# Blocks of Wv*Wo, Wv's pieces and the fold's first stage in a fused attention and feed-forward kernel: fewer blocks by DRAM, more slots, other places for sums and stores

### Which function is being tuned?

```python
# per batch row: x [2048, 2048]; RANK 64, 16 heads of 128, H = 8192
xn = layernorm(x)
qf, kf = xn @ Wq.T, xn @ Wk.T                    # Wq, Wk [64, 2048]
attn = softmax(qf @ kf.T)                        # every head's weights are 1: one matrix for all heads
att_out = (attn @ (xn @ Wv.T)) @ Wo.T            # heads side by side: [2048, 2048]
hidden = fwht(silu(xn @ W1.T) * (xn @ W3.T))     # W1, W3 [8192, 2048]; orthogonal Hadamard transform
out = x + att_out + hidden @ W2.T                # W2 [2048, 8192]
```

### What does the change do?

Of the right half's seven blocks of Wv*Wo, the four with numbers 0, 1, 2 and 6 go through DRAM; blocks 2, 4 and 5 of the second set of products (`pos` 2, 5, 6) are made again by DVE out of loaded ones (`b_sums_again`), and DVE's piecewise sums fall from five to two. The store of A number 3 is issued 14 instead of 9 products behind its score. Wv's pieces for the first four column tiles have four slots instead of two, and the loads wait for no slot. A fold step that runs right behind a unit's sixth product (`pos` 5) gets its two sums in the same unit instead of the next. The stores of `t1ev` are issued by SP instead of ACT. `...` marks what is left out.

```diff
@@ -31,6 +31,7 @@
 ROW_MAX, EXPONENT, ROW_SUM, ROW_SCALE, A_SUMS, A_STORE = 0, 2, 4, 5, 7, 9
+A_STORE_LATE = 14
@@ -214,10 +216,10 @@
     wob = [at("wob0", 128, DT * 1024, BF16), at("wob1", 168, DT * 1024, BF16)]
-    wvab = at("wvab", 160, 8 * 512, BF16)
+    wvab = at("wvab", 160, 16 * 512, BF16)
...
     wbl = at("wbl", 212, 2 * 512, BF16)
-    wbh = at("wbh", 184, 5 * 512, BF16)
+    wbh = at("wbh", 184, 2 * 512, BF16)
@@ -302,7 +304,7 @@
     for _f, _at in enumerate(first_end):
-        t1_store_at[min(7 * u + pos + 2 for u in range(NU) for pos, late in ((1, -2), (3, 2), (5, 4))
+        t1_store_at[min(7 * u + pos + 2 for u in range(NU) for pos, late in ((1, -2), (3, 2), (5, 5))
@@ -394,14 +396,14 @@
             def store_wb(j):
-                eng.wait_ge(wbs_done, 5 * (j + 1))
+                eng.wait_ge(wbs_done, 2 * (j + 1))
...
                     eng.dma_start(out=wb_rows[:, :, j, :],
-                                  in_=bs[:, 4096 * (j % 2):4096 * (j % 2) + 7 * 512].rearrange("p (i x) -> p i x", i=7)
+                                  in_=bs[:, 4096 * (j % 2):4096 * (j % 2) + 4 * 512].rearrange("p (i x) -> p i x", i=4)
...
                     eng.dma_start(out=wb_rows[:, 0:2, j, :], in_=blocks(wbl)).then_inc(wb_out[j % 2], 16)
-                    eng.dma_start(out=wb_rows[:, 2:7, j, :], in_=blocks(wbh)).then_inc(wb_out[j % 2], 16)
+                    eng.dma_start(out=wb_rows[:, 2:4, j, :], in_=blocks(wbh)).then_inc(wb_out[j % 2], 16)
@@ -416,10 +418,10 @@
             eng.wait_ge(wb_out[1], 16 * 5)
-            for pos in range(7):
+            for i, pos in enumerate((0, 1, 3, 4)):
...
                 eng.dma_start(out=bsum(UB[pos]).rearrange("p (d x) -> p d x", d=8),
-                              in_=s_wb[UB[pos]]).then_inc(wb_in[pos], 16)
+                              in_=s_wb[(0, 1, 3, 2)[i]]).then_inc(wb_in[i], 16)
@@ -431,6 +433,14 @@
                               ).then_inc(t1_in[n % 3], 16)
+
+            def store_t1(i):
+                eng.wait_ge(ev1, 2 * i + 2)
+                t, c = divmod(i, 2)
+                for h in range(2):
+                    eng.dma_start(out=s_t1[:, c, h, :, t, :],
+                                  in_=cols(t1ev, i % 2, 2048)[64 * h:64 * h + 64, :].rearrange("p (e y) -> p e y", e=2)
+                                  ).then_inc(t1_out[i % 2], 16)
@@ -480,6 +490,8 @@
                         store_hid(u // 2 - 1)
+                    for f in t1_store_at[7 * u + pos]:
+                        store_t1(f)
@@ -524,9 +536,7 @@
                     i = k // 2
-                    if i >= 2:
-                        eng.wait_ge(wva_done, 4 * (i - 1))
-                    eng.dma_start(out=cols(wvab, i % 2, 2048), in_=wva[i]).then_inc(wva_in[i % 2], 16)
+                    eng.dma_start(out=cols(wvab, i, 2048), in_=wva[i]).then_inc(wva_in[i], 16)
@@ -639,15 +649,11 @@
                 if j < 7:
-                    v = [bs[:, 4096 * (j % 2) + 512 * i:4096 * (j % 2) + 512 * (i + 1)] for i in range(7)]
+                    v = [bs[:, 4096 * (j % 2) + 512 * i:4096 * (j % 2) + 512 * (i + 1)] for i in range(4)]
                 else:
-                    v = [cols(wbl, i, 512) for i in range(2)] + [cols(wbh, i, 512) for i in range(5)]
-                eng.tensor_tensor(out=v[4], in0=v[0], in1=v[1], op=ALU.subtract).then_inc(wbs_done, 1)
-                eng.tensor_tensor(out=v[5], in0=v[3], in1=v[6], op=ALU.subtract).then_inc(wbs_done, 1)
-                eng.tensor_tensor(out=v[2], in0=v[0], in1=v[6], op=ALU.add).then_inc(wbs_done, 1)
-                eng.wait_ge(wbs_done, 5 * j + 2)
-                eng.tensor_tensor(out=v[1], in0=v[1], in1=v[6], op=ALU.add).then_inc(wbs_done, 1)
-                eng.tensor_tensor(out=v[3], in0=v[0], in1=v[3], op=ALU.add).then_inc(wbs_done, 1)
+                    v = [cols(wbl, i, 512) for i in range(2)] + [cols(wbh, i, 512) for i in range(2)]
+                eng.tensor_tensor(out=v[1], in0=v[1], in1=v[3], op=ALU.add).then_inc(wbs_done, 1)
+                eng.tensor_tensor(out=v[2], in0=v[0], in1=v[2], op=ALU.add).then_inc(wbs_done, 1)
@@ -782,6 +788,17 @@
+            def b_sums_again(pos):
+                eng.wait_ge(u_full, uf(7, pos))
+                p0, p1, op, first, second = {2: (bsum(0), bsum(6), ALU.add, 0, 2),
+                                             5: (bsum(2), bsum(1), ALU.subtract, 0, 1),
+                                             6: (bsum(3), bsum(2), ALU.subtract, 3, 2)}[pos]
+                eng.wait_ge(wb_in[first], 16)
+                eng.wait_ge(wb_in[second], 16)
+                if pos > 2:
+                    eng.wait_ge(bs2_done, 1)
+                eng.tensor_tensor(out=bsum(UB[pos]), in0=p0, in1=p1, op=op).then_inc(bs2_done, 1)
+
@@ -801,6 +818,8 @@
                 g, pos = divmod(q, 7)
+                if g == 7 and pos == 6:
+                    b_sums_again(2)
@@ -812,6 +831,8 @@
                     a_sums(SCORE.index(q - A_SUMS) // 2)
+                if g == 8 and pos in (2, 3):
+                    b_sums_again(pos + 3)
@@ -848,7 +869,7 @@
                 nonlocal summed, first
-                while first < NB and first_end[first] <= 7 * u + {0: -9, 1: -2, 3: 2, 5: 4}[pos]:
+                while first < NB and first_end[first] <= 7 * u + {0: -9, 1: -2, 3: 2, 5: 5}[pos]:
@@ -1124,14 +1145,14 @@
                 elif j == 7:
-                    dst = blocks(wbh)[:, 1:5:3, :] if e else blocks(wbl)
+                    dst = blocks(wbh) if e else blocks(wbl)
...
                     slot = bs[:, 4096 * (j % 2):4096 * (j % 2 + 1)].rearrange("p (i x) -> p i x", x=512)
-                    dst = slot[:, 3:7:3, :] if e else slot[:, 0:2, :]
+                    dst = slot[:, 2:4, :] if e else slot[:, 0:2, :]
@@ -1219,8 +1240,9 @@
                     scale_rows(SCORE.index(q - ROW_SCALE))
-                if q - A_STORE in SCORE and SCORE.index(q - A_STORE) % 2 == 1:
-                    store_a(SCORE.index(q - A_STORE) // 2)
+                for j in range(8):
+                    if q == SCORE[2 * j + 1] + (A_STORE_LATE if j == 3 else A_STORE):
+                        store_a(j)
@@ -1441,8 +1453,10 @@
                     eng.wait_ge(xs_done, 20)
-                if g == 8:
-                    eng.wait_ge(wb_in[pos], 16)
+                if g == 8 and pos in (0, 1, 3, 4):
+                    eng.wait_ge(wb_in[(0, 1, 3, 4).index(pos)], 16)
+                if g == 8 and pos in (2, 5, 6):
+                    eng.wait_ge(bs2_done, (2, 5, 6).index(pos) + 1)
@@ -1473,13 +1487,13 @@
                 else:
-                    eng.wait_ge(wva_in[(k // 4) % 2], 16 * ((k // 4) // 2 + (k // 4) % 2))
+                    eng.wait_ge(wva_in[k // 4], 16)
...
                 for dt in range(4):
-                    mm = wvo_mm(0, dt, wvab[:, (k % 8) * 512 + dt * 128:(k % 8) * 512 + (dt + 1) * 128], k,
+                    mm = wvo_mm(0, dt, wvab[:, k * 512 + dt * 128:k * 512 + (dt + 1) * 128], k,
```

More of the change, by code:

```diff
@@ L129, in build_program @@
     s_ws = nc.dram_tensor("s_ws", [7, 128, 2, 4 * KS, 512], BF16, kind="Internal").ap()
-    s_wb = nc.dram_tensor("s_wb", [7, 128, 8, 512], BF16, kind="Internal").ap()
+    s_wb = nc.dram_tensor("s_wb", [4, 128, 8, 512], BF16, kind="Internal").ap()
     wb_rows = s_wb.rearrange("i p d x -> p i d x")
@@ L144, in build_program @@
     wo_in = [sem(f"wo_in{i}") for i in range(DT // 2)]
-    wva_in = [sem(f"wva_in{i}") for i in range(2)]
+    wva_in = [sem(f"wva_in{i}") for i in range(4)]
     wv_in = [sem(f"wv_in{i}") for i in range(3)]
@@ L151, in build_program @@
     wb_out = [sem("wb_out0"), sem("wb_out1")]
-    wb_in = [sem(f"wb_in{i}") for i in range(7)]
+    wb_in = [sem(f"wb_in{i}") for i in range(4)]
+    bs2_done = sem("bs2_done")
     u_full, ucopy, ucomb, uc21, sc_exp = sem("u_full"), sem("ucopy"), sem("ucomb"), sem("uc21"), sem("sc_exp")
@@ L1283, in evict_second @@
                                    scale=float((-2.0 if h else 2.0) / np.sqrt(H))).then_inc(ev2, 1)
[L1285 to L1291, removed]
             def store_ws(n):
@@ L1306, in fold_evicts @@
                     store_ws(n)
-                for f in t1_store_at[7 * u + pos]:
-                    store_t1(f)
             for u in range(NU):
```

### Where does the old version spend its time?

The page is one execution under the profiler, slowest core; times in us unless marked ns, Lnnn a source line. Parts: engine busy times, 40 slices in busy tenths (PEclk is TensorE's granted clock), DMA queues, the critical chain, the costliest instruction groups (busy, mean ns, idle before and its releaser), DMA issues.

```text
span 2969.4 us, 42455 instructions; the slowest of 8 cores (2957.3 to 2969.4 us)
## 1 busy us (share of the span) xinstructions
PE 2906.8 (98%) x14638; PEld 1302.0 (44%) x14928; DVE 1958.2 (66%) x2526; ACT 780.9 (26%) x981; POOL 116.3 (4%) x211
## 2 busy tenths in 40 slices
PE   7999989999999999999999999999999999999999
PEld 3454434444444444444444444444444444444444
DVE  1355765777777776766767676767647666676875
ACT  1353542222222222224344334343110000000000
POOL 1100000000000000000000000000000000000000
PEclk9999999999999999999999999999999999999999
DMA  9993468999999888758778787876786876767774
GB/s 184 204 223 91 147 225 182 180 173 167 171 164 176 161 174 160 154 150 183 202 200 201 185 210 187 215 187 167 197 241 187 225 201 192 233 199 200 220 234 140
DMA packets 302894, 555.97 MB, mean 187 GB/s; under 512 B 74336, under 2 KB 210528, under 8 KB 276960
## 3 DMA queue, kind: packets, MB, share of 16 engines
q1 hardware_dynamic: 165200, 271.68, 31.3%
q0 software_dynamic: 29808, 142.10, 30.8%
q10 hardware_dynamic: 107680, 139.48, 14.8%
HBM read 459.33 MB, written 204.47 MB: 224 GB/s over the span
## 4 chain that ended last, share of the span: by engine, by line
PE 94%; DMA 3%; issue 1%; DVE 1%; ACT 0%; DVEq 0%; ACTq 0%; SPq 0%; POOLq 0%
PE ps L1584 49%; PE ps L1634 28%; PE ps L1390 7%; PE ps L1464 6%; PE ps L1533 1%; PE ps L1522 1%; DMA t1b<-s_t 1%; DMA bs<-s_wb 1%; DMA s_t<-t1ev 1%; DMA wvb<-wvb_ 1%; PE ps L1502 0%; PE ps L1410 0%; DMA wof<-wo 0%; DMA wvab<-wva 0%; DVE t1ev L844 0%
## 5 line engine op out<-in xcount | busy, mean ns | idle before, releaser
L1584 PE MATMUL ps<-xq,wset 128*128 128x512 bf16 x4996 | 1143.8, 379 | 12.9 <-issue 4.3
L1584 PEld LDWEIGHTS ps<-xq,wset 128*128 128x128 bf16 x5120 | 493.8, 98 | 614.4 <-issue 30.8
L1634 PE MATMUL ps<-bt,at 128*128 128x512 bf16 x2194 | 490.3, 379 | 2.4
L1584 PE MATMUL ps<-xq,raw 128*128 128x512 bf16 x2006 | 479.5, 380 | 4.3 <-issue 2.9
L1634 PE MATMUL ps<-bt,st 128*128 128x512 bf16 x1647 | 370.1, 379 | 1.7
L1634 PEld LDWEIGHTS ps<-bt,at 128*128 128x128 bf16 x2240 | 219.2, 98 | 264.3
L1584 PEld LDWEIGHTS ps<-xq,raw 128*128 128x128 bf16 x2048 | 197.1, 98 | 246.8 <-issue 16.0
L1634 PEld LDWEIGHTS ps<-bt,st 128*128 128x128 bf16 x1680 | 164.3, 98 | 198.5 <-issue 0.7
L1464 PE MATMUL ps<-bs,xq 128*128 128x512 bf16 x877 | 197.3, 381 | 8.7 <-DMA bs<-s_wb 7.2
L1390 PE MATMUL ps<-wob,wvb 128*128 128x512 bf16 x873 | 194.9, 379 | 2.6 <-DMA wvb<-wvb_ 1.2
L1329 ACT ACTIVATE ps<-ps 128x1024 f32<-128x1024 f32 x28 | 28.2, 1008 | 533.8 <-PE ps L1634 533.8
(11 more groups left out here) (131 smaller groups left out, 2460.0 us busy)
## 6 DMA issues: line engine op xcount, KB each, us to landing
bt<-s_ws SPq DMA_DIRECT2D x56, 1280.0 KB, 9.7
raw<-w POOLq DMA_DIRECT2D x64, 1024.0 KB, 11.8
s_hs<-hid SPq DMA_DIRECT2D x64, 896.0 KB, 8.2
s_ws<-wsb ACTq DMA_DIRECT2D x64, 896.0 KB, 6.2
at<-s_hs SPq DMA_DIRECT2D x56, 1024.0 KB, 7.4
w2b<-w POOLq DMA_DIRECT2D x64, 512.0 KB, 12.7
s_t<-t1ev ACTq DMA_DIRECT2D x128, 256.0 KB, 9.7
t1b<-s_t SPq DMA_DIRECT2D x128, 256.0 KB, 6.1
```

Of the source, the lines that this page charges most:

```text
L1584: mm = eng.matmul(bank(ubank(u, pos)), lhs[:, c * 1024 + d * 128:c * 1024 + (d + 1) * 128], xq[:, XBLK[i] * 8192 + d * 1024 + q * 512:XBLK ...
L1634: mm = eng.matmul(into[:, t * 512:(t + 1) * 512], lhs[:, k, t * 128:(t + 1) * 128], cols(rhs, k, 512), start=(k == 0 and pos < 2), stop=(k ...
```

### How fast was the old version?

| | |
|---|---|
| median of 3 runs | 2970.77 us (2965.21 to 3173.76) |
| profiled execution | 2970.93 us, span 2969.4 us on the slowest core (core 0) |
| spans of the eight cores | 2957.3 to 2969.4 us, granted TensorE clock 0.998 to 0.999 of full speed |
| TensorE matmul busy (PE) | 2906.8 us, 98% of the span |
| VectorE (DVE) / ScalarE (ACT) busy | 1958.2 us, 66% / 780.9 us, 26% |
| DMA | 555.97 MB, mean 187 GB/s |

### What was expected?

TensorE was taken to bound the kernel, busy 2906.8 of 2969.4 us, so only its waits could be won: 2970.8 - 4 (blocks) - 2 (Wv's pieces) - 2 (fold) = 2962.8, said as 2963 us, range 2955 to 2973.

### Did it help?

The kernel needs nearly the same time, 0.23% more.

The kernel after takes 1.0023 of the kernel before, 95% interval [1.0013, 1.0033], so it is slower by about 7 us. So in these two executions the best core became faster and the slowest slower.

A forecast was written before the change was run, and what follows sets the result against it.

The forecast's parts named there:

- TensorE's waits are all that can be won: Whole kernel: TensorE busy 2906.8 of 2969.4 us, its arithmetic untouched; waits in reach total 18.0 us, 0.6%, the ceiling.
- the first stage, 6 us forecast: Blocks of Wv*Wo and Wv's pieces: fewer loads and four slots were to win 4 and 2 us.
- 4 us for the blocks: Wait for Wv*Wo's blocks coming back: four loads for seven win 4 of 7.2 us, 3 given back for DVE's sums.
- 2 us for Wv's pieces: Wait for Wv's pieces: four slots let loads be issued earlier, DMA engines nearly full, so 2 of 4.2 us won.
- about half: Stretch of the block loads: with four loads and A's store moved behind them, traffic falls by about half.
- the fold's term: In the fold, earlier sums and stores issued by an idle queue should win 2 of 6.6 us.
- The 6.6 us: Fold waits in reach: 4.0 us for DVE's t1ev, perhaps 2.6 us behind a long wait for a store; 2 to be won.
- The 2.6 us behind a store: TensorE's wait behind one long wait for a store of t1ev, counted as perhaps in reach, 2.6 us.
- The strongest way to a slower kernel: DVE's three sums and the fold's 2 x 1.2 us delay combinations: 1 us in some ten units, 6 at ninth tile, 2979 us.

### Why was the prediction wrong?

The forecast was 2963 us, 8 us below the 2970.8 us of before; measured was a slower kernel, by 0.23%.

**The cause.** The kernel became slower because two edits of the fold met on one slot: its sums asked for it sooner, and its store landed later. DVE's sums for the fold go into two slots (`t1ev`), each emptied by stores to DRAM. With the stores issued by SP, the first ones stand in its queue behind the 0.9 MB store of the first hidden rows, and on the cores where that store is slow (25.4 to 32.5 us) they land 22.7 to 24.3 us after issue instead of 15 to 17 us, means of a store's two halves. With the sums moved into the same unit, DVE asks for the slot 4.5 us sooner (534.87 instead of 539.41 us on core 5; about 4 us sooner counted from the fold's first sums, which began 0.5 us earlier). Together DVE stood 12.9 us, TensorE stood 12.9 us behind it, and the fold's first half took 750.8 us on that core where 734.7 us is the least that any trace shows. With the stores by ACT again the wait was 2.6 us at most and the ratio 0.9998 [0.9988, 1.0009]; with only the first store of hidden rows moved out of SP's queue, the wait was also 2.6 us at most and the median 2963.3 us; with the sums in the next unit again but the stores by SP, DVE still waited 7.96 us. With both undone there was no such wait and the median was 2959.7 us against 2965.5 us of before. Neither edit alone makes the whole loss: by medians each alone gave back about the 6 us that the rest of the change wins, and both together twice that. Both together were timed on another chip, against the kernel before on that chip, so "twice" compares two ratios.

**Right in the main: TensorE's waits are all that can be won.** Its matmuls are the same, and the last stage takes 846 to 847 us on every core before and after. What the forecast left out is that a wait costs clock besides: the 12.9 us made the fold's first half 16.1 us longer.

**Right in size, in part by luck: the first stage, 6 us forecast and 5 to 6 measured.** The forecast gave 4 us for the blocks and 2 us for Wv's pieces. The kernel with only the first stage's edits has a median 5.8 us lower; how that divides was read from traces of one execution each, and no run parts the edits. By the traces the first fold step starts at 513.0 us before and 507.7 us after (means of eight cores). TensorE's waits for Wv's pieces fell from 4.2 to 2.4 us, means of eight cores, as forecast. The stretch of U's products, from the first of them to the first fold step, fell from 239.7 to 237.1 us, so the blocks won 2.6 us and not 4. DVE's first sum stood 6.67 us for its block on core 5, and TensorE 4.2 us for the sum and 1.2 us for a combination behind the last sum, where it had stood 7.2 us for the blocks on core 0 before. The traffic of core 5 between 362 and 392 us fell from 8.83 to 7.42 MB, a sixth, where the forecast had said about half. The blocks' term was too high, and 0.9 us ahead of U's products that no term had forecast made up for most of it. (The four blocks that still go through DRAM are 0, 1, 3 and 6; 2, 4 and 5 are made again.)

```profile
364.00 7.19 SPq L423 DMA_DIRECT2D bs<-s_wb  x4
...
380.05 2.29 DVE L800 TENSOR_TENSOR bs<-bs 128x4096 bf16<-128x4096 bf16 x1 [6.67 <-DMA bs<-s_wb]
...
382.59 7.08 PE L1478 MATMUL ps<-bs,xq 128*128 128x512 bf16 x24 [4.25 <-DVE bs L800]
```

These rows are the timeline of core 5 after: four loads issued in 7.19 us, the sum waiting for one of them, and TensorE for the sum.

**Wrong: the fold's term, "the earlier sums and stores issued by an idle queue should win 2 of 6.6".** In place of a gain of 2 us stood a loss of about 13 us: 5.8 us won without the fold's edits, some 7 us lost with them. The step took the issuing engine for what delays a store. SP was idle, but its queue wasn't empty: a store 3.5 times as large had been issued 7 us before. And it put the earlier use of a slot at no cost. The 6.6 us weren't there to be won by it either. The waits for `t1ev` at the fold's own steps, 4.0 us in five waits before, are 3.6 us in five waits in the kernel after and also with both fold edits undone, so the fold's edits saved nothing there. The 2.6 us behind a store stood on two of the eight cores before (2.6 and 2.1 us), and with both fold edits undone they are gone as well.

**Half seen: the other side.** The strongest way to a slower kernel was given as many small holds of combinations, 1 us in ten units, 2979 us in all. The order that does the harm was named, sums placed ahead of the last combination of a unit. But the price came in one wait and through a slot, which the forecast had not followed: when the store that empties it lands, and how much room lies between that and the next use. In the trace of before that room could be read. These rows are the first two stores of `t1ev` on core 5, issued at 519.6 and 520.3 us (issue and landing, least/median/most):

```profile
L1289 ACTq DMA_DIRECT2D s_t<-t1ev x2: 606/638/671, 519.6 to 520.3; - x2
...
DMA to landing us min/median/max: 13.9/16.3/18.6
```

The later one landed at 520.3 + 18.6 = 538.9 us, and the slot was used again at 539.4 us: half a us of room, where the use was moved by 4.5 us. Over the eight cores the room was 0 to 2.5 us. So the earlier sums alone were bound to meet the store wherever it landed no sooner than before, and in the kernel after they did so on three of the four cores with a quick rows' store, for 3.4 to 3.7 us; with the stores by ACT again and the early sums kept, DVE stood 1.9 to 2.5 us on four cores.

**The metric.** Over the runs behind the ratios the median core took 2959.5 us after (7 runs) and 2960.6 us before (24 runs, on another chip). But 12 of 56 core spans after were over 2968 us, and 4 of 192 before, and six of the seven runs after had such a core. In the profiled run it was the four cores with the long wait. With eight cores and the slowest counted, what meets one core in five sets the time of most runs. That it was this wait in the other runs too is not shown, as only one was traced.

### What carries over to other kernels?

Before a small store is moved to another engine's queue, look at what that queue holds at the moment when the store's slot is next wanted; the room is the time from the landing of the slot's last store to its next use, read per core and at its tightest place, not the median landing (9.7 us before, 9.2 us after, which shows an improvement). A sum placed earlier in an engine's program asks for its slot earlier, and everything behind it in that program waits with it. Where the slowest of several cores counts, read the waits of all cores.

### What did the runs show of the hardware?

What stands ahead in a queue delays what is behind it. Stores of 256 KB behind one of 896 KB landed in 22.7 to 24.3 us where that one took 25.4 to 32.5 us, and in 13.4 to 15.4 us from another engine's queue at the same moment of the kernel, with that one taking 21.3 to 26.6 us on four cores. Store by store the order isn't strict: on core 2 after, the first half of the small store landed 18.5 us after issue, at 534.9 us, before the large one, at 541.8 us, and the second half 29.3 us after issue, at 546.5 us; on three of the four slow cores the first half came before the large one. The Trainium skill, DMA: Bandwidth & Descriptors, section "Queues, rings and completion order", says that each DMA engine takes turns between the queue rows that have work and that SP and ACT own one row each, whose descriptors are consumed in order on each engine. The landing times above agree with that; single turns can't be seen in them.

An idle TensorE loses clock as well as time. Granted clock of core 5 after in stretches around the wait of 539.4 to 552.3 us (us; busy of PE, PEld, DVE, ACT and POOL; PEclk, DMA share, GB/s):

```profile
520.00:537.00 17.00, 16.27 (x104) 7.10 (x103) 9.25 (x12) 5.10 (x6) 1.60 (x3) 1.00 1.06 169
552.00:556.00 4.00, 3.69 (x9) 1.31 (x10) 3.69 (x7) 0.00 (x0) 0.00 (x0) 0.50 0.58 169
556.00:560.00 4.00, 4.00 (x16) 1.57 (x14) 1.98 (x3) 0.55 (x1) 0.00 (x0) 0.81 0.53 162
560.00:564.00 4.00, 4.00 (x35) 1.74 (x34) 2.69 (x3) 1.08 (x2) 0.53 (x1) 1.00 0.10 11
```

Behind the 12.9 us in which it stood, the granted clock was 0.50, which is 1.2 of 2.4 GHz, and full again from 560 us; the fold's first half grew by 750.8 - 734.7 = 16.1 us, 3.2 us more than the wait. With the sums in the next unit, waits of 5.0 and 1.6 us cost core 3 744.3 - 734.7 = 9.6 us, 3.0 us more than the waits.

Left open: why the same 896 KB store lands in 9.4 to 14.5 us on some cores and in 16.5 to 35.4 us on others, in every one of the kernels. No run was made for it.
